# A mixture-of-experts stage joined to the attention's program, with the first expert's weights split inside the attention's tail

### Which function is being tuned?

```python
x = x + _L0_xattn_ref(_layernorm(x), ctx_1024, ctx_1024, mask, Wq, bq, Wk, bk, Wv, bv, Wo, bo)   # 16 heads of 16
x = x + _L0_attn_ref(_layernorm(x), q1_w, q2_w, k1_w, k2_w, v_w, c_w, lambda_q1, ...)             # B = 4, T = 256, C = 256
x = x + _L0_ffn_ref(_layernorm(x), combine_weights, top_idx, W1, b1, W2, b2)

def _L0_ffn_ref(hidden_states, combine_weights, top_idx, W1, b1, W2, b2):    # 1024 tokens, D 256, E 8, C 512, FF 1024
    x = hidden_states.reshape(-1, d)
    tok = top_idx.T                                   # 8 experts x 512 tokens
    gathered = x[tok]
    h = gelu(einsum('ecd,edf->ecf', gathered, W1) + b1[:, None, :])
    out_e = einsum('ecf,efd->ecd', h, W2) + b2[:, None, :]
    w = combine_weights[tok, e_ids]
    out = zeros_like(x).at[tok.reshape(-1)].add((out_e * w[..., None]).reshape(-1, d))
```

### What was edited?

The experts' block is gone; its instructions come behind the attention's on each engine, in the same block. SyncE loads the experts' tables and the weights of experts 0 and 1 during the third and fourth batch. ScalarE and VectorE split the first expert's weights between the steps of the last batch's tail; ScalarE's square root for the third batch's layer norm moves ahead, and VectorE takes the last batch's variances ahead of the third batch's layer norm. GpSimd gathers the combine weights of experts 0 and 1 when its part of the attention is done, and waits for the stores of `xn2` before it gathers rows. `x2` is no longer stored or loaded: x stays in SBUF. The experts use the attention's identity matrix and its PSUM tensors (`acc` lies in `score`), `b1` comes transposed from the host, and `x_out` lies in the memory of `w2[0]`. What is left out below is the layout of SBUF, semaphores, and functions that moved unchanged.

```diff
     return first, then
 
 
-def attention_stage(nc, x, ctx_t, packed_cross, packed_q, mask, mask_rows, q_parts, k_parts, x1, packed, lambdas, parts, x2, xn2):
+def attention_stage(nc, x, ctx_t, packed_cross, packed_q, mask, mask_rows, q_parts, k_parts, x1, packed, lambdas, parts, xn2,
+                    combine_weights, top_idx, W1, b1, W2, b2, out):
 
     NT = NTOK // P
     FIRST, THEN = self_ring()
...
-            def store_x2(b):
-                sp.wait_ge(c_read, b + 1)
-                sp.dma_start(x2[NQ * b:NQ * (b + 1), :].rearrange("(n p) d -> p n d", p=P), x_in[:, 2 * b:2 * b + 2, :])\
-                    .then_inc(x2_stored, 16)
-
             def store_xn2(b):
                 sp.wait_ge(x_normed, 2 * b + 2)
                 sp.dma_start(xn2[NQ * b:NQ * (b + 1), :].rearrange("(n p) d -> p n d", p=P), xn_out[:])\
@@ -1093,17 +1092,18 @@
             load_max(1)
             for i in range(4):
                 load(12 + i)
+            load_tables, load_expert, run_experts = experts.sync(sp)
+            load_max(2)
+            sp.wait_ge(scored, NEXP * 2)
+            load_tables()
+            load_expert(0, 0)
+            store_xn2(0)
+            load_max(3)
+            sp.wait_ge(scored, NEXP * 3)
+            load_expert(1, 1)
             for b in range(1, B):
-                if b >= 2:
-                    store_xn2(b - 2)
-                store_x2(b - 1)
-                if b + 1 < B:
-                    load_max(b + 1)
-            store_xn2(B - 2)
-            store_x2(B - 1)
-            store_xn2(B - 1)
-            sp.wait_ge(x2_stored, 16 * B)
-            sp.wait_ge(xn2_stored, 16 * B)
+                store_xn2(b)
+            run_experts()
 
         @block.gpsimd
         def _(pool):
@@ -1171,7 +1171,11 @@
                     pool.wait_ge(s_read, 2 * b)
                 pool.tensor_add(z[:, g, :], term[0][:], term[1][:]).then_inc(z_done, 1)
 
+            make_iota, gather_weights, run_experts = experts.gpsimd(pool)
             for b in range(B):
+                if b == 2:
+                    pool.wait_ge(v_ready, 2 * B)
+                    make_iota()
                 for n in range(NEXP):
                     mask_prob(b, n)
                     if dens_at(b, n):
@@ -1180,6 +1184,9 @@
                         combine(*values_at(b, n))
             multiply_dens(B - 1, NG - 1)
             combine(B - 1, NG - 1)
+            gather_weights(range(2))
+            pool.wait_ge(xn2_stored, 16 * B)
+            run_experts()
 
         LAST_OUT = (0, 2)
 
...
+            clear_sums, run_experts = experts.tensor(pe)
+            pe.wait_ge(exp_done, NEXP * B)
+            clear_sums()
+            run_experts()
 
         @block.scalar
         def _(act):
...
+            x_roots(B - 2)
             square(B - 1, NG - 2)
             take_den(B - 1, NG - 1)
             square(B - 1, NG - 1)
-            x_roots(B - 2)
+            round_first, run_experts = experts.scalar(act)
+            round_first(range(0, 2))
             roots(B - 1)
+            round_first(range(2, PIECES))
             x_roots(B - 1)
+            run_experts()
 
         @block.vector
         def _(dve):
@@ -1661,8 +1676,11 @@
                 for kind, b, i in pieces_between(1, k):
                     if kind == "QK":
                         split(4 * b + i - 1)
+            number_tokens, split_first, run_experts = experts.vector(dve)
             for b in range(B):
                 for n in range(NEXP):
+                    if b == B - 1 and n == NEXP - 2:
+                        number_tokens()
                     if max_pair_at(b, n):
                         max_pair(*max_pair_at(b, n))
                     if n == 7 and b + 1 < B:
@@ -1680,13 +1698,17 @@
                     if b > 0 and n == 9:
                         residual(b - 1)
             cross_terms(B - 1, NG - 1)
-            normalize_out(B - 2)
             take_var(B - 1)
             inverse(B - 1)
+            normalize_out(B - 2)
+            split_first(range(0, 1))
             scale_heads(B - 1, 0)
+            split_first(range(1, 2))
             scale_heads(B - 1, 1)
+            split_first(range(2, PIECES))
             residual(B - 1)
             normalize_out(B - 1)
+            run_experts()
...
-def moe_stage(nc, x2, xn2, combine_weights, top_idx, W1, b1, W2, b2, out):
+Experts = namedtuple("Experts", "sync gpsimd tensor scalar vector")
+
+
+def expert_programs(nc, ctx, ident, score, ring, low, x_in, xn2, combine_weights, top_idx, W1, b1, W2, b2, out):
 
     NT = NTOK // P
-    with ExitStack() as ctx:
-        def sb(name, shape, dt):
-            return ctx.enter_context(nc.sbuf_tensor("e_" + name, shape, dt))
+    with ExitStack() as memory:
+        sb, close = allocator(nc, memory, "e_")
 
         def sem(name):
             return ctx.enter_context(nc.semaphore("e_" + name))
 
...
+        x_out = w2[0][:]
+        ph = ring[0:2]
+        shared = [ring[2][:], low[:].rearrange("p m q -> p (m q)")]
         pt = shared[1]
         po = [shared[i][:, 0:D] for i in (0, 1, 0, 0)]
-        acc = psum("acc", [P, NT, D])
-
-        idx_loaded, b_loaded, b2_loaded, x_loaded = sem("idx_loaded"), sem("b_loaded"), sem("b2_loaded"), sem("x_loaded")
+        acc = [score[k // 4][:, k // 2 % 2, k % 2, :] for k in range(NT)]
+        acc_banks = [score[k // 2][:, k % 2, :, :] for k in range(4)]
...
+            def load_tables():
+                sp.dma_start(idx[:], top_idx.rearrange("(p t) e -> p t e", t=ST)).then_inc(idx_loaded, 16)
+                sp.dma_start(b1_cols[:], b1).then_inc(b_loaded, 16)
+                sp.dma_start(b2_all[:], b2.rearrange("(o e) d -> o e d", o=1).broadcast_to([P, E, D])).then_inc(b2_loaded, 16)
+
+            def load_expert(n, par):
                 sp.dma_start(w1[par][:], W1[n].rearrange("(c p) f -> p c f", p=P)).then_inc(w_loaded[par], 16)
                 sp.dma_start(w2[par][:], W2[n].rearrange("(f p) d -> p f d", p=P)).then_inc(w_loaded[par], 16)
 
-            load(0, 0)
-            sp.wait_ge(gT_done, DC)
-            sp.dma_start(b2_all[:], b2.rearrange("(o e) d -> o e d", o=1).broadcast_to([P, E, D])).then_inc(b2_loaded, 16)
-            load(1, 1)
-            sp.dma_start(x_in[:], x2.rearrange("(t p) d -> p t d", p=P)).then_inc(x_loaded, 16)
-            with sp.Fori(0, E // 2 - 1) as i:
-                for par in range(2):
-
-                    sp.wait_ge(w_split, PIECES * (2 * i + par + 1))
-                    load(2 * i + par + 2, par)
-            for t in range(NT):
-                sp.wait_ge(summed, t + 1)
-                sp.dma_start(out[t * P:(t + 1) * P, :], x_out[:, t, :]).then_inc(stored, 16)
-            sp.wait_ge(stored, 16 * NT)
-
-        @block.gpsimd
-        def _(pool):
-            pool.memset(ident[:], 0.0).then_inc(ident_set, 1)
-            pool.iota(iota_i[:], pattern=[[1, NTOK]], base=0, channel_multiplier=0).then_inc(iota_set, 1)
-            pool.wait_ge(ident_set, 1)
-            pool.affine_select(out=ident[:], in_=ident[:], compare_op=ALU.not_equal, fill=1.0, base=0,
-                               pattern=[[-1, P]], channel_multiplier=1).then_inc(ident_set, 1)
-            pool.wait_ge(idx_set, 1)
-
-            for n in range(E):
-                par = n % 2
-                if n >= 2:
-
-                    pool.wait_ge(turned, DC * (n - 1))
-
-                    pool.wait_ge(weight_set, n - 1)
-                for t in range(ST):
-                    pool.indirect_dma_start(g[par][:, t, :], None, xn2,
-                                            bass.IndirectOffsetOnAxis(ap=idx_clamped[:, t, n:n + 1], axis=0))\
-                        .then_inc(gathered[par], 16)
-                for t in range(ST):
-                    pool.indirect_dma_start(weight_rows[:, n, t, :], None, combine_weights,
-                                            bass.IndirectOffsetOnAxis(ap=idx[:, t, n:n + 1], axis=0))\
-                        .then_inc(weights_in[par], 16)
-
-        @block.tensor
-        def _(pe):
-
-            pe.wait_ge(consts_set, 2)
-            for k in range(NT // 2):
-                pe.matmul(acc[:, 2 * k:2 * k + 2, :], zeros[0:1, 0:P], zeros[0:1, :], start=True, stop=False)
-            pe.wait_ge(ident_set, 2)
-            pe.wait_ge(b_loaded, 16)
-            pe.transpose(shared[0][:, 0:P], b1_rows[:], ident[:]).then_inc(b1_turned, 1)
-            pe.wait_ge(b1_done, 1)
+            def run():
+                sp.wait_ge(gT_done, DC)
+                with sp.Fori(0, E // 2 - 1) as i:
+                    for par in range(2):
+
+                        sp.wait_ge(w_split, PIECES * (2 * i + par + 1))
+                        load_expert(2 * i + par + 2, par)
+                for t in range(NT):
+                    sp.wait_ge(summed, t + 1)
+                    sp.dma_start(out[t * P:(t + 1) * P, :], x_out[:, t, :]).then_inc(stored, 16)
+                sp.wait_ge(stored, 16 * NT)
+
```

(221 more changed lines are left out.)

### What did one profiled run look like?

How to read it: one execution, slowest core, us unless ns; L and a number is a source line. 1 busy time by engine, 2 the same in 40 slices (tenths; PEclk the granted TensorE clock), 3 DMA queues, 4 the chain that set the end, 5 groups by cost and what they waited for, 6 DMA issues and landing times. The chain is left out here.

```text
span 1456.0 us, 39165 instructions
## 1 busy us (share of the span) xinstructions
PE 1365.8 (94%) x16495; PEld 847.5 (58%) x16495; DVE 1021.3 (70%) x1808; ACT 850.5 (58%) x1146; POOL 350.9 (24%) x494
## 2 busy tenths in 40 slices
PE   4999999999999999999999999999888749999998
PEld 2445555555555555555555555454655429899997
DVE  5677777777777777777777798256565347677775
ACT  2337777776777776777776778932556523423331
POOL 5213333101133201033200000340434342233200
PEclk8999999999999999999999999999899969999999
DMA  7745645423355433355532220268110055222200
GB/s 292 267 161 180 213 164 200 162 84 123 110 187 183 158 107 101 125 182 172 175 115 82 81 69 21 96 220 272 57 49 18 24 182 168 73 86 74 73 1 29
DMA packets 83452, 186.96 MB, mean 128 GB/s; under 512 B 10232, under 2 KB 39256, under 8 KB 81240
## 3 DMA queue, kind: packets, MB, share of 16 engines
q1 hardware_dynamic: 70040, 141.48, 29.0%
q10 hardware_dynamic: 10368, 37.75, 7.8%
q0 software_dynamic: 2880, 5.38, 1.5%
HBM read 136.31 MB, written 47.71 MB: 126 GB/s over the span
## 5 line engine op out<-in xcount | busy, mean ns | idle before, releaser
L783 DVE TENSOR_REDUCE max_parts<-ring 128x1 f32<-128x512 f32 x1024 | 642.6, 685 | 193.9 <-PE ring L551 193.3
L710 ACT ACTIVATE prob<-score 128x1024 f32<-128x1024 f32 x512 | 521.4, 1025 | 104.1 <-PE score L597 103.9
L610 PE MATMUL low<-prob,val 128*17 128x256 f32 x4096 | 320.5, 385 | 0.3 <-ACT head_out L704 0.2
L551 PE MATMUL ring<-stack,qs 64*128 64x512 f32 x1024 | 274.2, 494 | 10.3 <-DMA stack<-mask_rows 9.2
L551 PEld LDWEIGHTS ring<-stack,qs 64*128 64x128 f32 x1024 | 111.4, 183 | 221.2 <-issue 119.6
L597 PEld LDWEIGHTS score<-qs,stack 64*128 64x128 f32 x2048 | 214.2, 185 | 27.4 <-ACT prob L710 15.2
L597 PE MATMUL score<-qs,stack 64*128 64x256 f32 x2048 | 226.0, 282 | 0.0
L335 POOL CAST k_part<-k_full 128x256 fp32r<-128x256 f32 x134 | 53.5, 399 | 351.7 <-ACT k_full L676 307.7
L512 PE MATMUL ring<-ctxr,weights 128*32 128x256 f32 x1792 | 117.3, 379 | 0.0
L610 PEld LDWEIGHTS low<-prob,val 128*17 128x17 f32 x4096 | 68.0, 95 | 70.7 <-ACT prob L710 0.6
L337 POOL TENSOR_TENSOR k_part<-k_full,k_part 128x256 fp32r<-128x256 f32 x134 | 98.6, 736 | 10.8
(11 more groups left out here) (224 smaller groups left out, 1857.1 us busy)
## 6 DMA issues: line engine op xcount, KB each, us to landing
stack<-k_parts SPq DMA_DIRECT2D x192, 256.0 KB
ctxr<-in_ctx ACTq DMA_DIRECT2D x72, 512.0 KB, 3.6
k_parts<-k_part SPq DMA_DIRECT2D x64, 512.0 KB, 4.1
e_w<-in_L_ffn_W SPq DMA_DIRECT2D x16, 1024.0 KB, 7.4
s_stack<-attn_parts SPq DMA_DIRECT2D x48, 256.0 KB, 4.1
attn_parts<-s_prob SPq DMA_DIRECT2D x32, 256.0 KB, 3.7
qs<-q_parts SPq DMA_DIRECT2D x36, 64.0 KB
stack<-mask_rows SPq DMA_DIRECT2D x64, 32.0 KB
```

Of the source, the lines that this page charges most:

```text
L551: pe.matmul(bank[:], qs[64 * j:64 * j + ROWS, V % QU, pair, qh * P:(qh + 1) * P], stack[V % 2][64 * j:64 * j + ROWS, pair, chunk * 512:(ch ...
L610: mm = pe.matmul(acc[32 * hq:32 * hq + DH + 1, :], val[U // QU % 2][:, kt, 4 * (U % QU) + hq, :], prob[s % 4][:, hq % 2, hq // 2, :], star ...
L710: act.activation(prob[s % 4][:], score[s % 2][:], ACT.Exp).then_inc(exp_done, 1)
L783: dve.tensor_reduce(max_parts[:, m // NMAX % 2, 4 * j + 2 * pair + qh, chunk:chunk + 1], ring[SLOT["max", m] % RING][:], AX.X, ALU.max).th ...
```

### How fast was the old version?

| what | value |
|---|---|
| time, median of 3 runs | 1458.86 us (1457.08 to 1460.01) |
| the profiled execution's own time | 1457.69 us |
| its span | 1456.0 us |
| mean granted TensorE clock | 0.979 |
| PE busy | 1365.8 us (94%) |
| DVE busy | 1021.3 us (70%) |
| ACT busy | 850.5 us (58%) |
| POOL busy | 350.9 us (24%) |

### Faster or slower?

Run time went down by 0.65%.

The kernel after took 1449.99 us in the median (1448.14 to 1451.28) against 1458.80 us (1457.08 to 1460.01) before: 8.8 us less, a ratio of 0.9935 (95% interval 0.9922 to 0.9947). The forecast was 1452.0 us, a ratio of 0.9953: the right way, but 1.9 us short of the gain. The forecast's ratio lies just outside the measured interval. The measured time stands at the lower end of the forecast's range, 1449.5 us, and as a ratio (0.9935 against 0.9936 for that end) just past it.

A forecast was written before the change was run, and what follows sets the result against it. The seam between attention and experts, where each step waits for one other engine, was to shrink from 21.8 to 15.5 us; 6.2 + 0.9 (tail) - 0.2 (splits) = 6.9 us gain, giving 1452.0 us, range 1449.5 to 1455.0.

The forecast's parts named there:

- Weights off the path: Seam before the first expert matmul: weights' load and split leave the path, leaving two rounds of transpose and split, 5.22 us.
- The gather's length: Seam, first gather to first transpose: 8.22 us, the length read from the kernel before.
- Store to first gather: Seam: the last xn2 store lands and GpSimd may gather some 2.1 us behind the store's issue.
- The tail: Attention's last batch: taking variances ahead of the third batch's layer norm returns 0.9 us; split pieces on VectorE cost 0.2.
- Behind the first expert matmul: Experts' part from the first matmul to the end: no change, same matmuls from a low clock.
- The rival: Attention's batches 2 and 3: early weights, token numbering and iota delay four steps by 2.5 us each, about 1462 us; slower 0.03.

### Why was the prediction right in its way and short in size?

**The main cause.** The kernel got 8.8 us faster because the experts' inputs that don't depend on the attention (the first expert's 2 MB of weights and the token numbers) are in SBUF before the attention ends. Between the last layer norm and the first expert matmul, 21.81 us became 14.66, which is 7.15 of the 8.81 us; the order of the tail gives 0.94 more, and 0.72 come behind the first expert matmul. With the first expert's weights requested only behind the last store (and split behind it), that stretch took 20.68 us and the kernel 1455.38 us; with only the token numbers loaded late, it took 17.38 us and the kernel 1454.57 us.

**Weights off the path (right).** The forecast was that the rows' transposes would go on without the weights' split and take two rounds of 2.61 us, 5.22 us. Measured: 5.21 us in place of 8.10. With the weights requested late again the step took 8.28 us.

**The gather's length (wrong, 1.19 us).** This step failed: the forecast carried the 8.22 us from the first gather to the first transpose over unchanged. They were measured with 2 MB of weights on the DMA engines at the same time; with nothing beside it the gather took 7.03 us. With the second expert's weights put beside it, it took 8.19 us again, and the first four gathers landed in 5.3 us in the median in place of 3.1 (5.2 before). The diff had moved exactly this traffic away. Of the 1.19 us, 0.74 lie between the fourth gather and the first transpose, where the traffic acts. The other 0.45 lie in the four gather instructions, the first of which took 1.35 us before and 0.94 after. That this one can be long without the traffic is shown by the kernel with its splits behind the tail (1.29 us); its cause is open. The Trainium skill, "DMA: Bandwidth & Descriptors", in the section "Latency and other measured facts", puts an access to HBM at 0.2 us on average and 2 us at high load; these runs agree in direction, with 2.2 us more to landing.

**Store to first gather (nearly right, 0.3 us too short).** 2.1 us were forecast behind the issue of the last store; measured are 2.42 us from the layer norm's end, of which the store's landing is 2.12. The Trainium skill, "DMA: Bandwidth & Descriptors", section "Anatomy of one DMA — SWDGE (gpsimd) path", gives about 2.0 us fixed, most of it the receipt of the write, plus the bytes at 436 GB/s, for DMAs that GpSimd issues. This store is issued by SyncE; if the same held for it, an estimate would be 2.6 us for these 256 KB, and the trace's 2.12 us decides. Of the 3.07 us by which this step got shorter (5.49 us before), 2.57 were the load and clamp of the token numbers, shown by loading them late, so joining the programs as such is left with about 0.5 us here; it was not tried alone.

**The tail (right, 0.24 us more than forecast).** A net 0.7 us were forecast, 0.94 measured. With the old order put back the tail took 17.00 us in place of 15.92, so the order gave 1.08 us where 0.9 were forecast, and the splits cost 0.14 (17.00 against 16.86 before) where 0.2 were forecast. The eight pieces of the split cost it little, as they fit into its pauses: the longest row of them ended at 1168.34 and the matmuls' result was taken at 1168.60. But nor do they gain: with all splits behind the tail, both engines did them while the rows were gathered and were done 3.2 us before the transposes. Counted from the layer norm's end the first matmul came 0.36 us later, and the first gather instruction, 1.29 us in place of 0.94, makes that. What that kernel lost ahead of the layer norm, 2.1 us, is TensorE at its lower clock, which kernels with the splits in the tail show as well. The forecast had not seen that the removed wait leaves a second pause, longer than all splits together.

**Behind the first expert matmul (wrong, 0.72 us).** No change was forecast. From that matmul to the end of the span were 263.79 us before and 263.61 with the sums in other banks, but 263.07 after and 262.93 to 262.97 in five variants of it. The matmuls that add rows to the sums follow each other at 0.1183 us in place of 0.1210, 512 of them, so 1.4 us; the rest gives 0.7 back, and where is open. Their place in PSUM is not the reason, since moving it in the kernel before left 0.1210. The layout of SBUF, which the change redid, is the suspect; it was not tried.

**The rival (did not happen).** The slower outcome was to come from 4 MB of early weights and the token numbering holding up the attention's last batches. In six traces the last squares start at 1153.5 us in the mean, as before at 1153.54, and the wait of TensorE's weight loads for the returned maxima (1.6 us before) is gone in after. Whether the early loads touch TensorE's clock stays open: it dipped between 1120 and 1140 us in four of the six traces and not in before. The second expert's weights load there in those four and in one of the two without a dip, so the load alone doesn't settle it, and each trace is one execution.

**The sum.** 6.9 forecast, plus 1.19 for the gather, 0.72 behind the first matmul and 0.24 in the tail, less 0.29 for the store, is 8.76 of the 8.8 us measured. That the sum comes so close is partly luck, as each step is read from one execution of each kernel.

### What carries over to other kernels?

When a change moves traffic away from a transfer that then becomes the critical one, don't carry that transfer's old length over: take it from a stretch without the traffic, or count the gain. Load what doesn't depend on the stage before during that stage; where the work on it runs (in pauses of the tail, or while the next transfer is under way) matters only if no later wait is long enough, so look for that wait first. And measure each step from a common event near it: here two profiles differ by 6.5 us where the change is worth 8.8, since their starts of the tail differ by 2.31 us.

### What did the runs show of the hardware?

TensorE's clock in a chain of short steps isn't the same from one trace to the next. The 64 matmuls of the last projection took 3.66 us in before and after and in the run with the old order, but 5.28 to 5.76 us in four other variants, whose edits don't touch them. The windows of TensorE around them (window, length, busy, granted clock, DMA share, GB/s), first with the splits behind the tail, then after:

```profile
1156.00:1160.80 4.80, 3.64 (x32) 0.50 0.24 58
1160.80:1166.60 5.80, 5.75 (x65) 0.62 0.03 4
```

```profile
1160.30:1164.80 4.50, 3.64 (x32) 0.51 0.25 62
1164.80:1168.60 3.80, 3.72 (x65) 1.00 0.08 7
```

In both, TensorE had come from a wait of 2.86 us for VectorE and ran 32 matmuls at the lower level, 1.2 GHz. In after the clock was back at 2.4 GHz for the whole projection, in the other only towards its end (0.50 up to 1165 us, 1.00 from 1166): 2.1 us, more than the tail's whole gain, and most of what this variant's tail (18.03 us) has over that of after (15.92 us). The Trainium skill, "TensorE: Matmul & The Clock Gate", section "HAM oscillation", tells of such returns to the lower clock where a kernel waits between groups of matmuls; these traces agree, and show that the return upwards can fall at another point of the same matmuls behind the same wait. The four slow projections are in the runs whose medians lie 1.6 to 5.4 us above that of after, the fast one of the variants in the run with the old order, which lies 0.9 us above. But each kernel has one trace, so whether this scatter belongs to a kernel or to an execution is not shown.

The same matmul (128x256 into the sums) ran at 0.1183 or 0.1210 us from start to start, not by its PSUM bank, and by what is not shown, but steadily: 0.118 us in all six traces of the changed kernel and its variants, 0.121 us in the two of the kernel before and its variant.
